# Thirteen warm-up matmuls on the preamble's constant of zeros, in place of ten on a tile that VectorE sets

## The chip, the cores and the metric

The kernel runs on all eight cores of one Trainium2 chip. The cores run the same program, each on its own sequence; they do not talk to each other. A core has engines with a queue of instructions each: TensorE (PE; its weight loads are shown apart as PEld), VectorE (DVE), ScalarE (ACT), GpSimd (POOL), and SyncE (SP), which issues transfers. They run side by side and wait for each other by semaphores. The metric is the device time in microseconds of the slowest core.

## The reference

For each of 8 sequences of 512 tokens with 128 channels, the input is normalised, and an attention layer with 16 heads of 8 channels (with a layer norm of its own) and a gated feed-forward layer are added to it.

```python
xn = _layernorm(x)                                   # over the 128 channels
# attention on xn, with a residual of xn
zn = (xn - mean(xn)) / sqrt(var(xn) + 1e-5) * ln_w + ln_b
q, k, v = split(zn @ W_qkv + b_qkv)                  # 16 heads of 8
attn = softmax(q @ k.T / sqrt(8))
att = xn + concat(attn @ v) @ W_proj + b_proj
# feed-forward on xn, x_prev is xn of the token before
xr, xk = mu_r * xn + (1 - mu_r) * x_prev, mu_k * xn + (1 - mu_k) * x_prev
ffn = sigmoid(xr @ W_r.T) * (square(relu(xk @ W_k.T)) @ W_v.T)
out = x + att + ffn
```

## The kernel before

Core i takes sequence i: 512 tokens in 4 tiles of 128. The order of every engine's work is written out by hand, one function per engine, and each wait is a `wait_ge` on a named semaphore.

Ahead of these functions stands a preamble (line 848 in the profile): GpSimd writes four small constants, among them `const-float32-0.0`, one column of zeros on 128 partitions, and then a barrier lets all engines go.

SyncE and ScalarE then issue the loads: the two halves of z first, then weights and constants. VectorE first sets the tile `warm` (128 by 128) to zero (line 673), then waits for the first half of z (line 677). As each half comes, it computes mean and variance (lines 678 and 681) and `var_eps` (line 683); GpSimd raises that to the power -1/2 (line 314); VectorE forms the normalised tiles `zn` (line 608), two tiles to a half.

TensorE begins with the warm-up: it waits for `warm` (line 509) and does ten matmuls of `warm` with itself (line 504), whose products nobody reads. They go to two banks of PSUM that scores use later. Then, in this order and with nothing that could overtake:

- `turn_zn`: four transposes of zn (line 516), each waiting for its tile
- ScalarE copies each turned half to `zn_T`, with scale and bias (line 352)
- `first_q` and `first_k`: products of zn_T with the weights of q and k of the first heads (line 458)
- the products of v (line 462)
- ScalarE takes the high part `q_hi` (line 358), VectorE `k_hi`, `q_pair`, `k_pair` (lines 622, 614, 626) and puts them in place for the scores (line 633)
- scores by halves (line 417), then 30 steps of scores (line 434), exponentials on ScalarE (line 381) and products with v (line 452), with the jobs of the second heads and of the feed-forward layer in between (`AFTER_STEP`)

At the end the heads are normalised and turned back, the last projection is done (line 462) and the output is stored. A check of the sums of the softmax decides whether an exact path is run; on these inputs it is not.

An fp32 matmul shows as two records in the trace: the ten matmuls are x20 on line 504.

Of the kernel before, what the change touches and what calls it, by code (L numbers as in the profile page):

```python
# [13 lines left out]
P = 128  # L14
# [12 lines left out]
PAIR = 2  # L27
# [13 lines left out]
EXP_SCALE = SCALE / GROW ** 2  # L41
SHIFT = 60.0
DEN_MIN, DEN_MAX = 1e-27, 1e28
WARM_UP = 10
FIRST = 2 * PAIRS


# [14 lines left out]
def build(nc, z, w_all, cols, rows, out):  # L62
    with ExitStack() as ctx:
        def sb(name, shape, dt=F32):
            return ctx.enter_context(nc.sbuf_tensor(name, shape, dt))

        def sem(name):
            return ctx.enter_context(nc.semaphore(name))
# [8 lines left out]
        row_sb = sb("row_sb", [P, 2, D])  # L77

        ident = sb("ident", [P, P])
        warm = sb("warm", [P, P])  # L80
        ones = sb("ones", [P, 1])
        minus_half = sb("minus_half", [P, NT])
        one_minus_mu = sb("one_minus_mu", [P, 2])
# [55 lines left out]
        bank = ctx.enter_context(nc.psum_tensor("bank", [P, 8, T], F32))  # L139
        S, J, O = 0, 4, 6  # L140
# [20 lines left out]
        s_bias = sem("bias_of_q_and_mu_steps_done")  # L161
        s_w_first = sem("weights_of_first_pair_done")
        s_w_second = sem("weights_of_second_pair_done")
        s_warm_in = sem("operand_of_warm_up_set")

        s_bn = sem("bn_stats_done")
        s_mv = sem("mean_var_done")
# [68 lines left out]
        def tile(t):  # L236
            return slice(t * P, (t + 1) * P)
# [168 lines left out]
        def _(pe):  # L406
# [93 lines left out]
                        mm.then_inc(s_v_ffn, 1)  # L500

            def warm_up(times):
                for i in range(times):
                    mm = nc.tensor.matmul(bank[:, S + PAIR + i % PAIR, 0:P], warm[:, :], warm[:, :], start=True, stop=True)  # L504
                return mm


            skips_exact = pe.mark_branch_hint_location()
            pe.wait_ge(s_warm_in, 1)
            warm_up(WARM_UP)  # L510
            pe.wait_ge(s_ident, 2)

# [52 lines left out]
            with nc.body("pe_exact", valid_engines=[mybir.EngineType.PE]):  # L565
                pe.wait_ge(s_y, len(Y_PARTS))
                for e in range(H):
                    g, j = divmod(e, GH)
                    if j == 0:
                        for x, w in enumerate((W_Q, W_K)):  # L570
                            for i in range(GH):
                                at = GH * DH * i + DH * g
                                mm = nc.tensor.matmul(bank[CW * i:CW * i + DH, J + x, :], w_sb[:, w, at:at + DH], zn_T[:, :],
                                                      start=True, stop=True)
# [5 lines left out]
                    for qt in range(NT):  # L580
                        mm = nc.tensor.matmul(bank[:, S + qt, :], x_q[rows_of, tile(qt)], x_k[rows_of, :], start=True,
                                              stop=True)
                    mm.then_inc(s_x_scores, 1)
                    pe.wait_ge(s_x_probs, NT * (e + 1))
                    for qt in range(NT):
                        for kt in range(NT):
                            mm = nc.tensor.transpose(bank[:, O, tile(kt)], probs[:, 0, qt, tile(kt)], ident[:, :])
                        mm.then_inc(s_x_turned, 1)
                        pe.wait_ge(s_x_copied, NT * e + qt + 1)
                        for kt in range(NT):  # L590
                            mm = nc.tensor.matmul(bank[:, O + 1, qt * DH:(qt + 1) * DH], x_probs_T[:, tile(kt)],
                                                  v_sb[:, kt, e, 0:DH], start=kt == 0, stop=kt == NT - 1)
                        mm.then_inc(s_x_pv, 1)
                pe.wait_ge(s_x_heads, H)
                for t in range(NT):
                    mm = nc.tensor.transpose(bank[:, J, tile(t)], x_msa[:, t, :], ident[:, :])
# [8 lines left out]
        def _(dve):  # L605
# [57 lines left out]
            def heads_normed(g, n, blocks):  # L663
# [5 lines left out]
                nc.vector.tensor_tensor(msa[:, blocks, DH * g:DH * (g + 1)], o_T[:, g % 2, blocks, 0:DH],  # L669
                                        rden.unsqueeze(2).to_broadcast([P, blocks.stop - blocks.start, DH]), ALU.mult)\  # L670
                    .then_inc(s_msa, 1)

            nc.vector.memset(warm[:, :], 0.0).then_inc(s_warm_in, 1)  # L673

            for i in range(2):
                dve.wait_ge(s_z[i], 16)
# [178 lines left out]
```

## Time and profile before

| | before |
|---|---|
| median of 3 runs | 53.37 us (53.35 to 53.52) |
| the profiled execution's own time | 53.62 us |
| its span (slowest core) | 51.8 us, cores 50.0 to 51.8 |
| TensorE busy | 43.8 us (85%) |
| ScalarE busy | 35.6 us (69%) |
| VectorE busy | 28.5 us (55%) |
| GpSimd busy | 9.6 us (18%) |

Span is the time from a core's first to its last instruction; the device time is 1.8 us longer. The chain of work that ended last is 40% VectorE, 24% TensorE and 17% ScalarE. In the first 10 us VectorE is idle for 3.0 us until z is there. The busy time of TensorE has the warm-up in it.

### The profile page before, as it was taken

To read this page: it belongs to the slowest core of one execution; us is meant where nothing else is said; L and a number is where in the kernel's file an instruction comes from. 1 tells how busy PE (TensorE), PEld (TensorE's weight loads), DVE (VectorE), ACT (ScalarE), POOL (GpSimd) and SP (SyncE) were. 2 spreads that over 40 slices of the span, in tenths; PEclk is the share of its full clock that TensorE was granted. 3 is DMA by queue.
4 is the path that set the end of the run, shared out by engine and by line. 5 is a ranking of instruction groups with operands and counts; after the bars stand their busy time and mean duration, and the time that the engine had idled before them with its cause. 6 is when DMAs were issued, how large, how long until landed. Compare 5 with 4: busy or idle time off the path is not lost.

```text
span 51.8 us, 861 instructions; the slowest of 8 cores (50.0 to 51.8 us)
## 1 busy us (share of the span) xinstructions
PE 43.8 (85%) x306; PEld 19.7 (38%) x306; DVE 28.5 (55%) x92; ACT 35.6 (69%) x42; POOL 9.6 (18%) x21
## 2 busy tenths in 40 slices
PE   1999589998999878999859999997999889873910
PEld 1999248773422012142041313415151322411600
DVE  1009840299999999898993005900019800059860
ACT  0723053449797999997997789599998999950000
POOL 4951996000004950000000000800000000000000
PEclk9999999999999999999999999999999999999997
DMA  0497200000000000000000000000000000000032
GB/s 0 91 274 190 77 30 0 0 0 0 0 0 6 0 0 13 0 0 0 0 0 0 0 0 0 0 0 0 0 13 6 0 0 0 0 0 0 0 125 77
DMA packets 1156, 1.17 MB, mean 23 GB/s; under 512 B 256, under 2 KB 1024, under 8 KB 1152
## 3 DMA queue, kind: packets, MB, share of 16 engines
q1 hardware_dynamic: 864, 0.98, 7.2%
q10 hardware_dynamic: 288, 0.14, 1.2%
q8 instruction: 2, 0.03, 0.2%
q14 instruction: 2, 0.02, 0.1%
HBM read 0.86 MB, written 0.26 MB: 22 GB/s over the span
## 4 chain that ended last, share of the span: by engine, by line
DVE 40%; PE 24%; ACT 17%; issue 7%; DMA 6%; POOL 1%; DVEq 0%; ACTq 0%; POOLq 0%
ACT probs L381 16%; PE bank L452 9%; DMA z_sb<-z 6%; DVE rows_qk L639 5%; PE bank L458 4%; PE bank L462 4%; PE bank L434 3%; DVE mixed L739 3%; DVE q_st L652 3%; PE bank L491 2%; DVE k_st L655 2%; DVE q_hi L649 2%; DVE k_hi L622 2%; DVE k_st L633 2%; DVE xn L608 2%
## 5 line engine op out<-in xcount | busy, mean ns | idle before, releaser
L381 ACT ACTIVATE probs<-bank 128x1024 f32<-128x1024 f32 x28 | 27.0, 1026 | 2.3 <-PE bank L434 1.9
L452 PE MATMUL bank<-probs,v_sb 128*32 128x512 f32 (+1 forms) x160 | 17.2, 517 | 0.5 <-ACT probs L391 0.3
L434 PE MATMUL bank<-q_st,k_st 32*128 32x512 f16 x60 | 10.6, 385 | 1.2 <-ACT probs L381 1.0
L434 PEld LDWEIGHTS bank<-q_st,k_st 32*128 32x128 f16 x60 | 2.6, 91 | 14.8 <-ACT probs L381 9.3
L452 PEld LDWEIGHTS bank<-probs,v_sb 128*32 128x32 f32 x160 | 3.5, 108 | 5.4 <-issue 2.7
L504 PE MATMUL bank<-warm 128*128 128x128 f32 x20 | 4.6, 429 | 1.0 <-DVE warm L673 1.0
L504 PEld LDWEIGHTS bank<-warm 128*128 128x128 f32 x20 | 4.3, 331 | 1.0 <-DVE warm L673 1.0
L458 PE MATMUL bank<-zn_T,w_first 128*128 128x256 f32 x8 | 3.5, 584 | 0.2 <-ACT zn_T L352 0.2
L338 POOL TENSOR_TENSOR k_act<-k_relu 128x512 f32<-128x512 f32 x1 | 1.0, 1041 | 13.6 <-DVE k_relu L743 13.6
L748 DVE SCALAR_TENSOR_TENSOR ffn<-gate,bank 128x512 f32<-128x512 f32 x1 | 0.7, 687 | 5.0 <-PE bank L462 5.0
L758 DVE STREAM_TRANSPOSE o_T<-bank 128x256 f32<-128x256 f32 x2 | 0.9, 450 | 4.6 <-PE bank L452 4.6
L743 DVE TENSOR_SCALAR k_relu<-bank 128x512 f32<-128x512 f32 x1 | 0.7, 692 | 4.1 <-PE bank L491 4.1
L622 DVE TENSOR_SCALAR k_hi<-bank,col_sb 128x128 f16<-128x128 f32 (+1 forms) x3 | 1.2, 390 | 2.9 <-PE bank L458 2.9
L333 POOL TENSOR_TENSOR y_part<-z_sb,xn 128x512 f32<-128x512 f32 x1 | 1.3, 1283 | 7.7 <-DVE xn L608 7.7
L639 DVE STREAM_SHUFFLE rows_qk<-bank 128x512 int32<-128x512 int32 x4 | 2.7, 732 | 0.0
L678 DVE BATCH_NORM_STATS2 bn<-z_sb 128x6 f32<-128x128 f32 x4 | 1.0, 282 | 3.0 <-DMA z_sb<-z 3.0
L352 ACT ACTIVATE zn_T<-bank,col_sb 128x256 f32<-128x256 f32 x2 | 1.1, 564 | 2.1 <-PE bank L516 2.1
L371 ACT ACTIVATE probs<-bank 128x512 f32<-128x512 f32 x4 | 2.1, 594 | 0.6 <-PE bank L417 0.6
L458 PEld LDWEIGHTS bank<-zn_T,w_first 128*128 128x128 f32 x8 | 2.1, 292 | 0.9 <-issue 0.4
L348 ACT ACT_TABLE_LOAD x1 | 1.3, 1283 | 1.6 <-PEq L848 1.6
L358 ACT ACTIVATE q_hi<-bank,b_q_low,col_sb 128x256 f16<-128x256 f32 x2 | 1.1, 564 | 1.8 <-PE bank L458 1.8
L462 PE MATMUL bank<-w_sb,msa_T 128*128 128x128 f32 x8 | 1.4, 300 | 1.0 <-DVE msa_T L763 0.9
(71 smaller groups left out, 52.1 us busy)
## 6 DMA issues: line engine op xcount, KB each, us to landing
w_sb<-w_all SPq DMA_DIRECT2D x1, 320.0 KB, 4.8
out<-y_sb SPq DMA_DIRECT2D x2, 128.0 KB, 1.7
z_sb<-z ACTq DMA_DIRECT2D x1, 128.0 KB, 3.4
z_sb<-z SPq DMA_DIRECT2D x1, 128.0 KB, 3.2
w_sb<-w_all SPq DMA_DIRECT2D x1, 128.0 KB, 3.3
row_sb<-rows SPq DMA_DIRECT2D x1, 128.0 KB, 5.6
col_sb<-cols ACTq DMA_DIRECT2D x1, 5.5 KB, 3.4
```

Source lines behind the costliest of these rows:

```text
L333: nc.gpsimd.tensor_tensor(y_part[:, :, :], z_sb[:, :, :], xn[:, :, :], ALU.add).then_inc(s_base, 1)
L371: nc.scalar.activation(probs[:, 0, PAIR * pair:PAIR * (pair + 1), half(i)], bank[:, first:first + PAIR, half(i)], ACT.Exp, scale=EXP_SCALE ...
L381: nc.scalar.activation(probs[:, u % SLOTS, heads, :], bank[:, first:first + PAIR, :], ACT.Exp, scale=EXP_SCALE, bias=-SHIFT).then_inc(s_pr ...
L434: mm = nc.tensor.matmul(bank[:, at, :], k_st[own, g, tile(kt)], q_st[own, g, :], start=True, stop=True)
L452: mm = nc.tensor.matmul(bank[CW * j:CW * (j + 1), at, 0:tokens.stop - tokens.start], v_sb[:, kt, GH * g + j, :], probs[:, u % SLOTS, j, to ...
L458: return nc.tensor.matmul(bank[:, at, to], w, zn_T[:, half(i)], start=True, stop=True)
L462: mm = nc.tensor.matmul(bank[:, at, tile(to0 + n)], of[:, tile(t)], w, start=True, stop=True)
L504: mm = nc.tensor.matmul(bank[:, S + PAIR + i % PAIR, 0:P], warm[:, :], warm[:, :], start=True, stop=True)
L622: nc.vector.tensor_scalar(k_hi[:, a:b], k_keys(a, b), low, None, ALU.mult).then_inc(s_k_hi, 1)
L639: nc.vector.stream_shuffle(rows_qk[:, g2, x, :].bitcast(I32), bank[:, JOB_BANK["qk"], :].bitcast(I32), rows_from).then_inc(s_qk_rows, 1)
L652: nc.vector.scalar_tensor_tensor(q_st[:, g, :], q_rows, bias, q_hi[:, :], ALU.add, ALU.subtract)\
L739: nc.vector.scalar_tensor_tensor(mixed[:, i, :], xn_T[:, P:P + T], col_sb[:, C_MU + i:C_MU + i + 1], mix_t[:, i, :], ALU.mult, ALU.add).th ...
```

## The change

The number of warm-up matmuls goes from 10 to 13. Both of their operands are now the constant of zeros of the preamble, read as 128 by 128: one column, read 128 times over (`nc.const_aps.tensor(0.0, [P, P])`). The tile `warm`, VectorE's memset of it, its semaphore and TensorE's wait for it are gone. The constant is written ahead of the opening barrier, so no wait takes the old one's place.

```diff
-WARM_UP = 10
+WARM_UP = 13
...
-        warm = sb("warm", [P, P])
...
-        s_warm_in = sem("operand_of_warm_up_set")
...
             def warm_up(times):
+                zeros = nc.const_aps.tensor(0.0, [P, P])
                 for i in range(times):
-                    mm = nc.tensor.matmul(bank[:, S + PAIR + i % PAIR, 0:P], warm[:, :], warm[:, :], start=True, stop=True)
-                return mm
+                    nc.tensor.matmul(bank[:, S + PAIR + i % PAIR, 0:P], zeros, zeros, start=True, stop=True)
...
             skips_exact = pe.mark_branch_hint_location()
-            pe.wait_ge(s_warm_in, 1)
             warm_up(WARM_UP)
             pe.wait_ge(s_ident, 2)
...
-            nc.vector.memset(warm[:, :], 0.0).then_inc(s_warm_in, 1)
-
             for i in range(2):
                 dve.wait_ge(s_z[i], 16)
```

TensorE at the start of the program before, with the semaphores waited for; `bank` is PSUM, line 516 are the transposes of zn, line 458 the products of q and k, line 462 those of v:

```order
L405 UNCONDITIONAL_BRANCH [waits barrier_Pool_Activation_PE_DVE_SP_release]
L508 BRANCH_PREFETCH_HINT
L504 MATMUL bank<-warm 128x128 [waits operand_of_warm_up_set]
L504 MATMUL bank<-warm 128x128 x9
L516 MATMUL bank<-ident,zn 128x128 [waits zn_tiles_done,ident_steps_done]
L516 MATMUL bank<-ident,zn 128x128 [waits zn_tiles_done] x3
L458 MATMUL bank<-zn_T,w_first 128x256 [waits zn_T_halves_done,weights_of_first_pair_done]
```

and now:

```order
L403 UNCONDITIONAL_BRANCH [waits barrier_Pool_Activation_PE_DVE_SP_release]
L506 BRANCH_PREFETCH_HINT
L503 MATMUL bank<-const-float32-0.0 128x128 x13
L513 MATMUL bank<-ident,zn 128x128 [waits zn_tiles_done,ident_steps_done]
L513 MATMUL bank<-ident,zn 128x128 [waits zn_tiles_done] x3
L456 MATMUL bank<-zn_T,w_first 128x256 [waits zn_T_halves_done,weights_of_first_pair_done]
```

The wait on the first matmul is gone, three matmuls are added, and what stands behind them is unchanged.

VectorE at the start of the program before; `bn` holds the statistics of a tile of z:

```order
L604 UNCONDITIONAL_BRANCH [waits barrier_Pool_Activation_PE_DVE_SP_release]
L673 MEMSET warm 128x128
L678 BN_STATS bn<-z_sb 128x6 [waits z_half0_loaded]
L678 BN_STATS bn<-z_sb 128x6
L681 BN_AGGR mean_var<-bn 128x2 [waits bn_stats_done] x2
```

and now:

```order
L601 UNCONDITIONAL_BRANCH [waits barrier_Pool_Activation_PE_DVE_SP_release]
L673 BN_STATS bn<-z_sb 128x6 [waits z_half0_loaded]
L673 BN_STATS bn<-z_sb 128x6
L676 BN_AGGR mean_var<-bn 128x2 [waits bn_stats_done] x2
L678 TENSOR_SCALAR var_eps<-mean_var 128x2 [waits mean_var_done]
```

The memset is gone, and the wait for z is the first thing that VectorE does.

## Rows read from the trace of the kernel before

**Rows 1.** Spans of all cores, with the mean granted TensorE clock.
```profile
core 0: 51.8 us, clock 0.995
core 1: 50.7 us, clock 1.000
core 2: 51.8 us, clock 0.967
core 3: 50.4 us, clock 0.986
core 4: 51.7 us, clock 0.967
core 5: 50.3 us, clock 0.996
core 6: 50.5 us, clock 0.994
core 7: 50.0 us, clock 1.000
```

**Rows 2.** Timeline, start to 1.1 us, core 0: start us, us, instruction.
```profile
0.82 0.17 DVE L673 MEMSET warm<- 128x128 f32 x1 [0.82 <-PEq L848]
```

**Rows 3.** Timeline of TensorE to 10 us: cores 0 to 7 in turn, idle before in brackets.
```profile
1.04 4.64 PE L504 MATMUL bank<-warm 128*128 128x128 f32 x20 [1.04 <-DVE warm L673]
6.32 1.31 PE L516 MATMUL bank<-ident,zn 128*128 128x128 f32 x4 [0.64 <-DVE zn L608]
7.80 2.47 PE L458 MATMUL bank<-zn_T,w_first 128*128 128x256 f32 x5 [0.16 <-ACT zn_T L352]
...
6.32 1.21 PE L516 MATMUL bank<-ident,zn 128*128 128x128 f32 x4 [0.64 <-DVE zn L608]
...
1.04 3.93 PE L504 MATMUL bank<-warm 128*128 128x128 f32 x20 [1.04 <-DVE warm L673]
6.23 1.21 PE L516 MATMUL bank<-ident,zn 128*128 128x128 f32 x4 [1.25 <-DVE zn L608]
7.53 2.90 PE L458 MATMUL bank<-zn_T,w_first 128*128 128x256 f32 x6
...
6.02 1.17 PE L516 MATMUL bank<-ident,zn 128*128 128x128 f32 x4 [0.80 <-DVE zn L608]
...
6.12 1.17 PE L516 MATMUL bank<-ident,zn 128*128 128x128 f32 x4 [1.11 <-DVE zn L608]
...
5.98 1.21 PE L516 MATMUL bank<-ident,zn 128*128 128x128 f32 x4 [0.30 <-DVE zn L608]
...
6.14 1.21 PE L516 MATMUL bank<-ident,zn 128*128 128x128 f32 x4 [0.47 <-DVE zn L608]
...
1.04 4.63 PE L504 MATMUL bank<-warm 128*128 128x128 f32 x20 [1.04 <-DVE warm L673]
5.67 1.21 PE L516 MATMUL bank<-ident,zn 128*128 128x128 f32 x4
6.98 1.53 PE L458 MATMUL bank<-zn_T,w_first 128*128 128x256 f32 x6
8.35 1.05 PE L462 MATMUL bank<-w_sb,zn_T 128*128 128x128 f32 x8
```

**Rows 4.** Line 504, core 0, then core 2: duration ns min/median/max, first and last start.
```profile
L504 PE MATMUL bank<-warm x20: 421/421/579, 1.0 to 5.3; 128*128 128x128 f32 x20
...
L504 PE MATMUL bank<-warm x20: 274/421/582, 1.0 to 4.7; 128*128 128x128 f32 x20
```

**Rows 5.** TensorE, core 2, one stretch: length, busy (count), granted clock, DMA share, GB/s.
```profile
7.50:10.30 2.80, 2.77 (x7) 0.50 0.02 3
```

**Rows 6.** Chain that ended last, core 0, in order of time: start, us.
```profile
7.09 0.57 ACT zn_T L352
7.80 2.06 PE bank L458 x4
9.98 0.35 DVE k_hi L622
```

## The prediction

> **What bounds the kernel now.** I read the spans of all cores first, because the time is that of the slowest of eight. [Rows 1] gives 50.0 to 51.8 us, in two groups: cores 0, 2 and 4 at 51.7 to 51.8, the other five at 50.0 to 50.7. They run one program on equal shapes, so the question is what the three have in common.
>
> Then TensorE in the first 10 us of every core. [Rows 3] has three pieces a core: the warm-up (line 504), the transposes of zn (line 516), and the first products of q and k (line 458). Subtract the start of the transposes from the span. Cores 1, 3, 5, 6, 7: 50.7 - 6.32, 50.4 - 6.02, 50.3 - 5.98, 50.5 - 6.14, 50.0 - 5.67, that is 44.3 to 44.4 each. Cores 0, 2, 4: 51.8 - 6.32, 51.8 - 6.23, 51.7 - 6.12, that is 45.5 to 45.6. So a core's span is the moment at which its transposes start plus 44.35 us, and three cores pay 1.15 to 1.2 us more.
>
> [Rows 3] shows where. On core 7 six records of line 458 take 1.53 us; on core 0 five take 2.47, on core 2 six take 2.90. The clock tells why: on core 2 the granted clock is 0.50, the lower level of 1.2 GHz, from 7.5 to 10.3 us [rows 5]. Core 4 has core 2's mean clock of 0.967 [rows 1] and the same excess. Core 0's mean clock of 0.995 doesn't show the same, though its warm-up has the records of the lower level [rows 4]; so there the durations decide, and five records at 0.49 us each are as slow as core 2's. So all three slow cores run the first products at 1.2 GHz. The chain of waits of core 0 has these products whole: 2.06 us of line 458 between ScalarE's zn_T and VectorE's k_hi [rows 6]. Core 2's six records take 2.90 us where core 7's take 1.53, so 0.23 more each: some 0.9 us on the four of the chain, and the rest of the 1.15 in what runs behind them before the clock is back.
>
> There are two ways into it. The warm-up's records take 421 ns at the lower level and 274 at the higher [rows 4]. Core 0 stayed low through its whole warm-up (4.64 us), sat idle for 0.64 us, and was still low in the products: the clock rose too late. Core 2's rose while the warm-up ran, so it was through after 3.93 us, at 4.97; it then idled 1.25 us until zn came, did the transposes, and fell back. Core 4 idled 1.11 us and fell too. Core 3 idled 0.80 us and kept the clock, core 7 did not idle [rows 3].
>
> **What the change does, step by step.**
>
> Start: TensorE waited for VectorE's memset, 0.82 to 0.99 us, and began at 1.04 [rows 2, 3]. The operand is now written ahead of the opening barrier. VectorE's first instruction behind that barrier starts at 0.82, so the start moves by 0 to 0.22 us; TensorE has a branch hint to pass too, and I take the middle, 0.11: a start at 0.93. VectorE's memset stood ahead of its wait for z and hid in it, so its loss is worth nothing on VectorE.
>
> Length: three more fp32 matmuls are six more records. Records overlap: (4.64 - 0.42) / 19 is 0.222 us from start to start with the slow first step in it, 0.42 / 2 is 0.21 without. Six cost 6 x 0.213 = 1.28 us at 1.2 GHz, and about 0.65 at 2.4 GHz. If the clock stays low throughout, the last record ends at 0.93 + 4.64 + 1.28 = 6.85, and what is behind it can start 0.21 before, at 6.64. If the clock rises at about 4.1 as on core 2, the end is 4.97 + 0.65 less some 0.06 of the earlier start, so 5.56. A cost that was hidden thus comes out: zn was ready between 5.67 and 6.32 [rows 3], and the transposes are queued behind the warm-up. On a core whose clock rises late they now start at up to 6.64, 0.3 to 0.97 late, and all that follows moves with them, as the constant 44.35 shows.
>
> Gain: a core like 2 or 4 idles 6.23 - 5.56 = 0.67 us in place of 1.25. That is below the 0.80 of core 3, which kept the clock. A core like 0 has no idle time left between warm-up and transposes: it is at work from 0.93 us to the end of the transposes near 7.3, where core 1, with the same gap of 0.64 as core 0, already had its clock in time. So I expect that both ways into the slow products close, and each closed one is worth 1.15 us on its core.
>
> Sum: the slowest core is then no longer one with slow products but the one whose transposes start last. Lower bound 6.32 (latest zn of the rows), upper bound 6.64, or 6.85 if nothing overlaps. Five of the eight warm-ups (cores 0, 1, 5, 6, 7; start of the transposes less the idle time is 5.67 or 5.68 on each) had their last record start at 5.26 without a rise; with a rise just after that the longer warm-up ends near 5.26 + (6.64 - 5.26) / 2 = 5.95, without one at 6.64. So their like now ends between 5.95 and 6.64, and of eight draws the last lies near the end: I take 6.60. 6.60 + 44.35 = 50.95, and 0.05 for transposes that may start slow, gives 51.0 against 51.8, so -0.8 us. The profiled execution took 53.62 for a span of 51.8, 1.8 outside of it: 52.8 by its measure. It lies 0.25 above the median of 53.37; part of that is a late zn on a slow core (6.32 where such cores have 6.12 to 6.32), which no longer sets the end, so I take off 0.2: **52.6 us**. With the bounds 6.32 and 6.85 this case alone covers 52.3 to 52.9.
>
> A rule on the overlap: on core 7 the products of v (line 462) start at 8.35 while line 458's run until 6.98 + 1.53 = 8.51 [rows 3], so the next group begins before the last record's end. "TensorE: Matmul & The Clock Gate" of the Trainium skill (Part 2) says that TensorE pulls weight loads ahead of matmuls in flight, but keeps the matmuls in order. By it the transposes start at 6.64 and not 6.85, and they cannot overtake the warm-up; the trace agrees on the first. Without the pull the sum would be 0.2 higher.
>
> **Rivals.**
>
> Some core still runs slow products (the clock falls back in the gap, or rises too late, on at least one of eight). For it: cores 0 and 1 have the same gap and different clocks, so the gap doesn't decide alone, and one core suffices. Against it: every gap that remains is shorter than one that was survived. Its price: 6.2 + 45.5 = 51.7, nearly the span before; on the median's scale 53.2 to 53.4. No change.
>
> In this the same skill page (Part 1) says that how many matmuls run cold varies from run to run of one kernel; the trace agrees in that eight cores rose at different times. By it the slow core need not be the same one twice, and this rival would show as a larger spread.
>
> Slower: the clock of a core like 0 still rises only after the products, and its warm-up ends at 6.64 to 6.85 in place of freeing TensorE at 5.5. Place: transposes on such a core. Price: 6.64 + 45.5 = 52.15, or 52.35, against 51.8: +0.35 to +0.55, so 53.7 to 53.9. It decides from the point at which one core is both late in rising and past its zn. For it: core 0 shows that 4.64 us of warm-up and the transposes were not enough. Against: that core had a hole of 0.64 us, which the longer warm-up fills.
>
> The change doesn't do what it says: reading one column 128 times over is slower than reading a tile, or TensorE starts no earlier. No row shows such a read. If the start stays at 1.04, everything is 0.11 later: 52.7. If records took longer than 421 ns the case turns into the slower rival. I hold that inside the others.
>
> **How the numbers follow.** Forecast (both ways into slow products closed) 0.79; a slow core remains, little change 0.13; slower 0.08. About 0.3% (0.16 us) is what a measurement of this kernel can tell from no change: the limits are 53.21 and 53.53. A little of the second case falls below 53.21: faster 0.80, same 0.12, slower 0.08. Range: from 52.3 up to 53.3, which takes in the forecast's bounds and half of the second case.
>
> **What would show each step.** TensorE's first record near 0.93; 26 records of the warm-up, 421 ns at the lower level; warm-up ends from 5.5 to 6.85, differing by core; transposes straight behind it on the late cores, after 6.4 on at least one; line 458's records near 0.38 us on every core, and no core at 0.50 between 7.5 and 10.3. Span less transposes' start near 44.35 on all cores. The prediction is wrong if any core keeps 45.5, or if the products behind the transposes are delayed more than the transposes.

## The result, and the profile after

| | before | with the change |
|---|---|---|
| median | 53.45 us (53.35 to 53.55, 4 runs) | 52.84 us (52.82 to 52.87, 4 runs) |
| profiled execution | 53.62 us | 52.87 us |
| span of the slowest core | 51.8 us | 51.1 us |
| span of the fastest core | 50.0 us | 50.3 us |

The ratio is 0.9887, 95% interval 0.9863 to 0.991: the change takes off 0.6 us, 1.1%. The forecast was 52.6, the range 52.3 to 53.3.

Two executions behind the experiments below are left out (one of the kernel before, one with thirteen), because the four cores of one die ran in them at a mean clock of 0.84 to 0.92 and they took 56.3 and 55.6 us; every other one is counted, since a slow core is the effect that is looked for.

The spans of all cores after the change, with the mean granted clock, answer to [rows 1]:

```profile
core 0: 50.7 us, clock 0.998
core 1: 50.6 us, clock 0.999
core 2: 50.3 us, clock 0.985
core 3: 50.3 us, clock 0.987
core 4: 50.7 us, clock 0.984
core 5: 51.1 us, clock 1.000
core 6: 50.7 us, clock 0.999
core 7: 50.7 us, clock 1.000
```

Before, the cores stood in two groups 1 us apart. Now there is one group, and the slowest core is 0.7 us faster. Nothing is to be read from the fastest core, 50.0 before and 50.3 here: in the other three executions of the changed kernel it took 49.9, 50.1 and 50.1 us.

TensorE in its first 10 us on cores 0, 2 and 5 in turn (timeline: start, us, instruction, count, idle before it), against [rows 3]. Line 503 is the warm-up, 513 the transposes of zn, 456 the first products of q and k:

```profile
0.96 5.62 PE L503 MATMUL bank<-const-float32-0.0 128*128 128x128 f32 x26 [0.96 <-PEq L843]
6.42 0.87 PE L513 MATMUL bank<-ident,zn 128*128 128x128 f32 x4
7.62 1.53 PE L456 MATMUL bank<-zn_T,w_first 128*128 128x256 f32 x6 [0.32 <-ACT zn_T L350]
...
0.96 4.78 PE L503 MATMUL bank<-const-float32-0.0 128*128 128x128 f32 x26 [0.96 <-PEq L843]
5.96 1.21 PE L513 MATMUL bank<-ident,zn 128*128 128x128 f32 x4 [0.22 <-DVE zn L605]
7.27 1.53 PE L456 MATMUL bank<-zn_T,w_first 128*128 128x256 f32 x6
...
0.96 5.90 PE L503 MATMUL bank<-const-float32-0.0 128*128 128x128 f32 x26 [0.96 <-PEq L843]
6.66 0.80 PE L513 MATMUL bank<-ident,zn 128*128 128x128 f32 x4
8.06 1.53 PE L456 MATMUL bank<-zn_T,w_first 128*128 128x256 f32 x6 [0.60 <-ACT zn_T L350]
```

Three things are to be seen. The six records of the first products take 1.53 us on each of these cores (on all eight, in fact), where those of cores 0, 2 and 4 of before took 2.79, 2.90 and 2.76 us (the row of core 0 in [rows 3] has only five records and 2.47 us, because that timeline stops at 10 us). The warm-up ends at very different times, 5.74 on core 2 and 6.86 on core 5, because the clock rose at different moments. And on cores 0 and 5 no idle time stands ahead of the transposes: zn waits for the warm-up now.

The granted clock does not settle this by itself. In the stretch in which core 2 of before had 0.50 [rows 5], the products (line 456 alone) have 1.00 on cores 2 and 5; but core 0 of before, whose products took 2.79 us, has 1.00 there as well. The rows are core 2 and core 5 after, then core 0 before, line 458 (length, TensorE busy, weight loads busy, clock, DMA share, GB/s; on core 2 the stretch takes in a later record of the line):

```profile
7.50:10.30 2.80, 1.43 (x7) 0.92 (x7) 1.00 0.00 0
...
7.50:10.30 2.80, 1.53 (x6) 1.06 (x6) 1.00 0.00 0
...
7.50:10.30 2.80, 2.50 (x6) 1.83 (x6) 1.00 0.00 0
```

What tells the level is how long the products take.

And the chain that ended last on core 5, its longest pieces up to the first products (start, us):

```profile
0.96 5.90 PE bank L503 x26
6.87 0.39 PE bank L513 x2
7.35 0.58 ACT zn_T L350
8.06 1.12 PE bank L456 x4
```

In [rows 6] the four records of the first products held 2.06 us of the chain; here it is 1.12. In exchange the chain now begins with the warm-up itself, 5.90 us of matmuls whose products nobody reads. Before, on core 0, it began with the load of z:

```profile
0.73 3.22 DMA z_sb<-z
```

### The profile page after: what moved, and what is told of

The parts are those of the page before. It is cut to its first block, busy times and chain, and to the rows that moved or that the text cites. A ratio compares the mean times of both kernels' runs of the same rounds, so it can differ in the third digit from the quotient of the medians.

```text
span 51.1 us, 872 instructions; the slowest of 8 cores (50.3 to 51.1 us)
## 1 busy us (share of the span) xinstructions
PE 43.2 (85%) x312; PEld 19.9 (39%) x312; DVE 28.3 (55%) x91; ACT 35.5 (70%) x42; POOL 9.6 (19%) x21
## 4 chain that ended last, share of the span: by engine, by line
DVE 38%; PE 33%; ACT 18%; issue 7%; DVEq 0%; ACTq 0%
ACT probs L379 16%; PE bank L503 12%; PE bank L450 9%; DVE rows_qk L636 5%; PE bank L460 4%; PE bank L432 3%; DVE mixed L734 3%; DVE q_st L649 3%; PE bank L489 2%; DVE k_st L652 2%; PE bank L456 2%; DVE q_hi L646 2%; DVE k_hi L619 2%; DVE k_st L630 2%; DVE xn L605 2%
## 5 line engine op out<-in xcount | busy, mean ns | idle before, releaser
L503 PE MATMUL bank<-const-float32-0.0 128*128 128x128 f32 x26 | 5.9, 427 | 1.0 <-PEq L843 1.0
L503 PEld LDWEIGHTS bank<-const-float32-0.0 128*128 128x128 f32 x26 | 5.6, 331 | 1.0 <-issue 1.0
L456 PE MATMUL bank<-zn_T,w_first 128*128 128x256 f32 x8 | 2.2, 401 | 0.6 <-ACT zn_T L350 0.6
L656 DVE STREAM_TRANSPOSE o_T<-bank 128x512 f32<-128x512 f32 x3 | 2.1, 707 | 0.0
L460 PE MATMUL bank<-w_sb,mixed 128*128 128x128 f32 x8 | 1.4, 300 | 0.7 <-DVE mixed L734 0.7
```

The source lines that it names most:

```text
L456: return nc.tensor.matmul(bank[:, at, to], w, zn_T[:, half(i)], start=True, stop=True)
L460: mm = nc.tensor.matmul(bank[:, at, tile(to0 + n)], of[:, tile(t)], w, start=True, stop=True)
L503: nc.tensor.matmul(bank[:, S + PAIR + i % PAIR, 0:P], zeros, zeros, start=True, stop=True)
L656: nc.vector.transpose(o_T[:, g % 2, :, :].rearrange("p b c -> p (b c)"), bank[:, O + g % 2, :])\
```

## The experiments

They ran in three sets on one chip, each beside the kernel before; whether the comparison above ran on the same chip is not on record. In these sets the kernel before is more uneven than in its four executions above: 52.23 to 55.0 us over 56 executions. The reason is the effect itself. An execution in which no core is slow (by the measure below) takes 52.5 us (16 of 56), one in which at least one is takes 53.9 (40 of 56).

Each execution gives eight spans and eight mean clocks. I call a core slow whose span is over 51.45 us. In the kernel before, these cores are of two kinds, as the forecast had it. In 55 of 448 the mean clock is 0.963 to 0.967, as on cores 2 and 4 of [rows 1] (the clock rose, fell back at about the start of the products and rose again behind them). In 21 of 448 it is 0.99 or more, as on core 0 of [rows 1] (the clock rose only at the end of the products, and the column shows nothing of it). Most executions have no trace; for them the kind is read from span and mean clock alone.

| warm-up | executions | median us | slow, fell back | slow, rose late |
|---|---|---|---|---|
| 10, tile and wait (before) | 56 | 53.75 | 55 of 448 | 21 of 448 |
| 10, no wait | 7 | 53.90 | 6 of 56 | 5 of 56 |
| 10, no wait, begun at 1.6 us | 6 | 52.73 | 1 of 48 | 0 of 48 |
| 11, no wait | 12 | 52.71 | 3 of 96 | 1 of 96 |
| 11, no wait, and two fillers | 12 | 52.67 | 0 of 96 | 1 of 96 (mean clock 0.989) |
| 12, no wait | 18 | 52.66 | 0 of 144 | 0 of 144 |
| 13, no wait (the change) | 17 | 52.84 | 0 of 136 | 0 of 136 |
| 13, tile and wait | 4 | 52.96 | 0 of 32 | 0 of 32 |
| 16, no wait | 4 | 53.42 | 0 of 32 | 4 of 32 over 51.45, see below |
| 12, no wait, hint behind | 6 | 52.73 | 0 of 48 | 0 of 48 |
| none | 2 | 54.29 | see below | see below |

**The change again, as yardstick.** No edit.

> The changed kernel once more, as the yardstick for the three beside it. Both theories: 52.84 us, no core with slow first products, slowest transposes of zn start near 6.6 us.

52.82 us (52.60 to 52.94, 12 executions), no slow core in 96. Against the kernel before, all executions of both, that is -0.9 us. The executions of the kernel before without a slow core, 52.53 us, are 0.3 us faster than the median of the change. So the change buys evenness and pays for it about 0.3 us where no core would have been slow.

**One half of the change alone: no wait, but ten.**

```diff
-WARM_UP = 13
+WARM_UP = 10
```

> The change without its three more matmuls: ten on the constant, without the wait. Theory A: one to four of eight cores run the first products at 1.2 GHz in every execution, spans of these 45.5 us behind their transposes, time 53.3 to 53.4, as before. Theory B (the earlier start and the missing wait bring the gain): 52.84.

53.90 us, 6 of 7 executions with a slow core. The median is where the kernel before has it (the 95% interval of the difference of medians, by resampling, is -0.39 to 0.39). Theory B, that the missing wait and the constant bring the gain, has fallen. Theory A had put the time at 53.3 to 53.4, which is 0.5 us too low; the core shown here has a late zn (6.62 us) on top of its slow products. Core 3 of the profiled execution shows the slow kind in which the clock rises late, with nothing changed but the operand and the start:

```profile
0.96 4.62 PE L503 MATMUL bank<-const-float32-0.0 128*128 128x128 f32 x20 [0.96 <-PEq L843]
6.62 1.36 PE L513 MATMUL bank<-ident,zn 128*128 128x128 f32 x4 [1.03 <-DVE zn L605]
8.09 2.60 PE L456 MATMUL bank<-zn_T,w_first 128*128 128x256 f32 x6
```

2.60 us for six records that take 1.53 at 2.4 GHz. Its span is 52.1 us, 45.5 behind its transposes, and the other seven cores of this execution have 50.0 to 50.6:

```profile
core 2: 50.0 us, clock 1.000
core 3: 52.1 us, clock 0.992
core 4: 50.6 us, clock 1.000
```

**The other half alone: thirteen, with tile and wait.** In the kernel before:

```diff
-WARM_UP = 10
+WARM_UP = 13
```

> The kernel before with thirteen warm-up matmuls: VectorE's tile and TensorE's wait for it are kept. Theory A (the count closes both ways into slow first products): no core above 51.25 us of span, the latest transposes 0.08 later than with the change, 52.9 us. Theory B (the missing wait or the constant operand brings the gain): slow cores as before, 53.4 to 53.9.

52.96 us, no slow core in 32 (the slowest has 51.3, just over the 51.25 expected), where the share of the kernel before would give five or six. None of the four executions has a slow core; at 16 in 56, that would come about by chance 7 times in 1000. So the count alone does it. The medians are 0.12 us apart, and the warm-up starts 0.08 later (1.04 against 0.96), but the 95% interval of that difference (by resampling, -0.01 to 0.39) takes in zero: what the wait costs is not shown. Core 0 (timeline, line 504 is the warm-up and 516 the transposes):

```profile
1.04 5.79 PE L504 MATMUL bank<-warm 128*128 128x128 f32 x26 [1.04 <-DVE warm L673]
6.67 0.73 PE L516 MATMUL bank<-ident,zn 128*128 128x128 f32 x4
```

The records of the tile and of the constant take the same 421 ns at the lower level ([rows 4], and core 5 after the change), so reading one column 128 times over costs nothing here:

```profile
L503 PE MATMUL bank<-const-float32-0.0 x26: 421/421/568, 1.0 to 6.4; 128*128 128x128 f32 x26
```

**Eleven and twelve.**

> Eleven warm-up matmuls on the constant, no wait. Theory A: the warm-up ends at 6.0 at the latest, so zn sets the start of the transposes on every core (5.9 to 6.35), and the time is 52.5 us in executions without a slow core and 53.3 in those with one; I expect a slow core in about half of them, and a wider spread than with thirteen. Theory B: 52.84.

52.71 us, but 3 of 12 executions at 53.8 to 54.1, with 4 slow cores in 96. I had expected one in half of the executions, and 53.3 us for them; it was a quarter, and they are slower than that.

> Twelve warm-up matmuls on the constant, no wait. Theory A (the gain is that no core runs the first products at 1.2 GHz, and the longer warm-up costs its own length on cores whose clock rises late): if twelve still keep every core at the higher level, the latest transposes move from 6.66 to about 6.35, where zn is the limit, so 52.6 us; if one core of eight misses, its span is its transposes' start plus 45.5 and the time about 53.3. Theory B (the gain comes from the earlier start and the missing wait, the count is of no account): 52.84 as with thirteen.

52.66 us, no slow core in 96: twelve suffice here, and are ahead of the 52.82 of thirteen.

**Twelve and thirteen once more.**

> Twelve warm-up matmuls once more, beside thirteen. Theory A with its tail: no slow core in 96, median 0.1 to 0.2 us below thirteen, 52.66 us. If the difference of the first pair was chance: equal to thirteen.

> The changed kernel as the yardstick beside them: 52.82 us, no slow core in 96.

52.69 against 52.97 in this set. Both sets together: twelve 52.66 (18 executions), thirteen 52.84 (17), difference -0.19 us, 95% interval -0.33 to -0.01 by resampling. No slow core in 144 of the one and 136 of the other. One core with twelve reached 51.3 and one with thirteen 51.4 us, at mean clocks of 0.992 and 0.999; those executions had no profile, so what they waited for stays open.

**Sixteen, for the price of the tail.**

> Sixteen warm-up matmuls, no wait. Theory A with its tail (what the warm-up runs beyond zn is paid in full): on a core whose clock rises at 6.9 the warm-up ends near 7.4, so the slowest span is 7.4 + 44.35 = 51.8 and the time 53.6, with no core's first products slow. Rival (the warm-up's end doesn't matter once every core is warm): 52.8.

53.42 us. The profiled execution's core 3, whose clock rose before the warm-up's end, and core 0 behind it:

```profile
0.96 6.35 PE L503 MATMUL bank<-const-float32-0.0 128*128 128x128 f32 x32 [0.96 <-PEq L843]
7.15 0.60 PE L513 MATMUL bank<-ident,zn 128*128 128x128 f32 x4
8.35 1.53 PE L456 MATMUL bank<-zn_T,w_first 128*128 128x256 f32 x6 [0.60 <-ACT zn_T L350]
...
0.95 5.56 PE L503 MATMUL bank<-const-float32-0.0 128*128 128x128 f32 x32 [0.95 <-PEq L843]
6.35 1.10 PE L513 MATMUL bank<-ident,zn 128*128 128x128 f32 x4
```

The products run at full clock (1.53 us), and yet core 3's span is 51.4: 7.15 + 44.2. All eight cores of this execution show products of 1.53 us. Four cores of the other three executions lie over 51.45 (51.6 to 51.8, mean clock 0.996 or 0.997). They have no trace: a start at 7.25 to 7.45 would give these spans and so would slow products, and which it was stays open. Three matmuls beyond thirteen cost 0.58 us on the median (95% interval by resampling 0.30 to 0.76), 0.19 each; of this the profiled execution shows 0.49, from a start at 6.66 to one at 7.15. The rival, that the end of the warm-up doesn't matter, has fallen. I had put 53.6, with a clock rising at 6.9 on some core; in the profiled execution the latest warm-up ended at 7.31.

**No warm-up at all.**

> No warm-up at all. Theory A: the transposes start when zn is ready, every core runs them and the first products at 1.2 GHz, and pays 1.15 us or somewhat more if the clock rises later than 10.9: spans of 51.7 to 52.8, time 53.8 to 54.5. Rival (the warm-up is worth nothing beyond the order of things): 52.5, as the executions of the kernel before in which no core is slow.

54.29 us (two executions), with spans of 51.2 to 52.7. Core 3, then core 4, and their spans:

```profile
5.79 1.35 PE L513 MATMUL bank<-ident,zn 128*128 128x128 f32 x4 [5.79 <-DVE zn L605]
7.26 2.90 PE L456 MATMUL bank<-zn_T,w_first 128*128 128x256 f32 x6
9.96 1.29 PE L460 MATMUL bank<-w_sb,zn_T 128*128 128x128 f32 x8
...
5.57 1.36 PE L513 MATMUL bank<-ident,zn 128*128 128x128 f32 x4 [5.57 <-DVE zn L605]
7.05 2.90 PE L456 MATMUL bank<-zn_T,w_first 128*128 128x256 f32 x6
9.74 1.91 PE L460 MATMUL bank<-w_sb,zn_T 128*128 128x128 f32 x8
```

```profile
core 3: 51.4 us, clock 1.000
core 4: 52.1 us, clock 1.000
```

Core 3's products take 2.90 us, as those of core 2 of before did [rows 3], and its span is 5.79 + 45.6. Five of the eight cores pay that much, 1.2 to 1.3 us. The other three pay more: cores 6, 2 and 4 end 45.8, 46.0 and 46.5 us behind their transposes. On core 4 the products of v behind (line 460) are slow too, 1.91 us where they take 1.05 at the higher level. So the price is that of all the work that runs before the clock rises, as the expectation had allowed. Core 4 had the earliest zn of the eight and still ended within 0.1 us of the slowest core. The mean clock of 1.000 beside 2.90 us shows again that the clock column can read full while the work runs at the lower level.

**Does the idle time make the clock fall back, or the number of matmuls?** Ten, begun behind GpSimd's small constants:

```diff
+            pe.wait_ge(s_const, 3)
             warm_up(WARM_UP)
```

> Ten warm-up matmuls on the constant, begun only when GpSimd has set its small constants, at about 1.6 us instead of 0.96: the same work on TensorE, 0.65 us nearer to the transposes. Theory A1 (cores with a mean clock of 0.967 fall back because of the idle time between warm-up and transposes): of these there were 30 of 232 cores in the kernel before, 6 of 56 with ten and no wait; now at most 3 of 96. Theory A2 (it is the number of matmuls alone that counts, wherever they stand): 10 to 13 of 96, as with ten begun early. Cores whose clock rises only behind the products (mean clock 0.99 and more, span over 51.25) stay by both at about 3 to 9 in 100. Time 52.5 without a slow core, 53.8 with one.

1 slow core in 48 (begun early: 11 of 56; before: 76 of 448), median 52.73. Core 0 of the profiled execution:

```profile
1.63 4.63 PE L503 MATMUL bank<-const-float32-0.0 128*128 128x128 f32 x20 [1.63 <-POOL ones L306]
6.06 1.06 PE L514 MATMUL bank<-ident,zn 128*128 128x128 f32 x4
```

The same twenty records in the same 4.63 us, moved 0.67 us towards the transposes, and the median is near that of twelve matmuls. The number of matmuls alone does not decide. With as many falls as ten begun early had (6 of 56), one or none in 48 would come up about 3 times in 100, so theory A2 is unlikely, though the eight cores of an execution are hardly eight free draws. I had expected the late-rising kind to stay; none was seen in 48, where 21 of 448 would give two, so that is open. Two cores of the profiled execution come near it: on cores 0 and 2 the six products take 1.69 us, the first of them still at the lower level. With six executions the share itself is loosely known.

The length of the idle time alone does not decide either. In the profiled execution of the yardstick above, with thirteen matmuls, core 3 has a late zn and is idle for 1.14 us, a little longer than core 4 of before, which was idle for 1.11 [rows 3] and fell back. Core 3 keeps the clock; the products of core 4 of before stand behind it:

```profile
0.95 4.54 PE L503 MATMUL bank<-const-float32-0.0 128*128 128x128 f32 x26 [0.95 <-PEq L843]
6.63 1.20 PE L513 MATMUL bank<-ident,zn 128*128 128x128 f32 x4 [1.14 <-DVE zn L605]
7.93 1.53 PE L456 MATMUL bank<-zn_T,w_first 128*128 128x256 f32 x6
...
7.43 2.76 PE L458 MATMUL bank<-zn_T,w_first 128*128 128x256 f32 x6
```

So more matmuls, or the same ones nearer to the transposes, take the slow cores away; by what rule the clock falls back is not shown.

**Fillers in the holes.** Eleven, and one more matmul behind each pair of transposes:

```diff
             turn_zn(0)
+            warm_up(1)
             turn_zn(1)
+            warm_up(1)
```

> Eleven warm-up matmuls, no wait, and one more behind each pair of the transposes of zn, where TensorE waits for VectorE or ScalarE. Theory A: the transposes start when zn is ready on every core, the fillers lie in holes of 0.1 to 0.6 us, and the slow cores that eleven left over (4 of 96) go or get fewer: 52.5 to 52.6 us. Rival: a filler of 0.22 to 0.43 us is longer than its hole and delays the chain on every core: 52.8; or slow cores remain: 53.8 in some executions.

52.67 us, one slow core in 96 against four of eleven alone. That is too few to call it better, and the median is that of twelve. The transposes start when zn is ready (6.69 us on core 4 of the profiled execution, whose span is 51.1), so a late zn is the limit there:

```profile
0.96 4.30 PE L503 MATMUL bank<-const-float32-0.0 128*128 128x128 f32 x22 [0.96 <-PEq L845]
6.69 0.49 PE L513 MATMUL bank<-ident,zn 128*128 128x128 f32 x2 [1.43 <-DVE zn L607]
7.02 0.39 PE L503 MATMUL bank<-const-float32-0.0 128*128 128x128 f32 x2
```

**The branch hint behind the warm-up.** Twelve:

```diff
-            skips_exact = pe.mark_branch_hint_location()
             warm_up(WARM_UP)
+            skips_exact = pe.mark_branch_hint_location()
```

> Twelve warm-up matmuls, no wait, and TensorE's branch hint issued behind the warm-up instead of ahead of it. If the hint is what holds the first matmul until 0.96 us, it now starts near 0.87 and the median is 0 to 0.09 us below that of twelve beside it; if not, no difference. No slow core, 52.6 us.

```profile
0.76 5.46 PE L503 MATMUL bank<-const-float32-0.0 128*128 128x128 f32 x24 [0.76 <-PEq L843]
```

The first matmul does start earlier, at 0.76 instead of 0.96, more than expected. The time is 52.73 beside 52.69: nothing that six executions of each can show. An earlier start only helps where the warm-up's end is the limit. In this profiled execution the slowest core waits for a late zn (transposes at 6.38 us on core 4); in those of twelve with the hint ahead, the slowest core waits for the warm-up (6.46 and 6.24 us). So some gain was to be had there, and why the medians show none stays open.

## Why the prediction was right, and where it was off

**Where the loss sat: held.** A core's span was to be its transposes' start plus 44.35. With the change it is 44.4 on core 5 (51.1 - 6.66), 44.3 on cores 0 and 2 (50.7 - 6.42, 50.3 - 5.96), and no core keeps 45.5. Over the profiled executions of all kernels with a warm-up, cores whose products took 1.53 to 1.69 us end 44.2 to 44.7 behind their transposes' start, and the four whose products took 2.60 to 2.90 end 45.5 to 45.6 behind it.

**Both ways into the slow products close: held, but one of its reasons is not borne out.** No slow core in the four executions of the comparison, and none in 136 in the experiments. The experiments add the proof of cause: the count alone does it, the missing wait with ten does not, and the same ten matmuls placed later do most of it, as far as six executions tell. The reason given for the falling kind was a gap below the 0.80 us that core 3 had survived. In the profiled execution of the comparison the longest gap was 0.42 us, so there it held; but with thirteen matmuls a gap of 1.14 us was survived too, in the experiments. So thirteen do not keep every gap short, and still no core fell back.

**The start: held in size.** 0.96 where 0.93 was forecast. The branch hint was named as one more thing on the way, and moving it shows 0.2 us behind it.

**The tail: held.** The warm-up was to end between 5.5 and 6.85, the slowest transposes to start at 6.60; it was 5.74 to 6.86, and 6.66. The overlap held too: on core 5 the transposes start 0.20 before the last record's end. The prediction laid this to weight loads that are pulled ahead. The overlap does not show that, since records within the warm-up overlap by as much: they are 421 ns long and start some 0.21 us apart. What bears on it is the weight load of the transposes, on core 5:

```profile
6.45 0.78 PEld L513 LDWEIGHTS bank<-ident,zn 128*128 128x128 f32 x4
```

The Trainium skill ("TensorE: Matmul & The Clock Gate", Part 2) says that TensorE pulls weight loads ahead of matmuls in flight and keeps the matmuls in order. The trace agrees: this load starts at 6.45, while the last warm-up matmul runs until 6.86, and the transposes start at 6.66, behind it in order. With sixteen the same tail costs 0.58 us more.

**The step that was off: from the span to the median.** The span was forecast at 51.0 and came to 51.1, the profiled execution at 52.8 and came to 52.87. Then I took off 0.2 because the profiled execution of before lay 0.25 above its median. This was the error: that distance most likely was the unevenness of the kernel before (its other executions in that comparison have no core spans, so it is not shown), and the changed kernel has 52.82 to 52.87 over four runs with nothing to take off. The term is mis-sized by 0.2 us, and it makes the forecast of -0.8 the measured -0.6. The reasoning ("no longer sets the end") was the very reason not to subtract.

**What the forecast did not see.** The kernel before is a mixture. I read eight cores of one execution, three of them slow, and took that for the rule. In the experiments 17 in 100 cores were slow (76 of 448), and 16 of 56 executions had none. Such an execution is 0.3 us faster than the change. The rival "slower" with a core both late and slow did not come up once in 136 cores. The Trainium skill ("TensorE: Matmul & The Clock Gate", Part 1) says that the number of matmuls at the lower clock varies between runs of one kernel. The trace shows how wide that is between the cores of one execution: the same warm-up took 4.78 to 5.90 us.

**Better than thirteen:** twelve, at 52.66 against 52.84, with an interval that only just leaves out zero. It gives back most of the tail, since a matmul is 0.2 us at the higher level and 0.4 at the lower.

## What to carry to other kernels

When the time is that of the slowest of several equal cores, compare cores before engines: subtract the moment of one common instruction from each span, and what remains names the cores that pay and how much. A warm-up is worth what its end is worth. It has to reach the first real matmul, and every matmul beyond that is paid in full. Ten matmuls placed later did nearly as well here as twelve, as far as six executions tell, so try to place it late before making it long, and count slow cores over many executions before choosing.

## What the runs showed of the hardware

- The clock can fall from 2.4 to 1.2 GHz after little idle time: core 2 of before was idle for 1.25 us, did its transposes and was at 0.50 from 7.5 us [rows 3, 5]. The length of the idle time alone doesn't decide: core 4 of before was idle for 1.11 us and its products took 2.76 us, and core 3 of an execution with thirteen was idle for 1.14 us and its products took 1.53.
- At 1.2 GHz six records of the first products take 2.90 us, at 2.4 GHz 1.53. A core so affected behind a warm-up ends 1.15 to 1.25 us later; without a warm-up it was 1.2 to 2.2 us, as on some cores the products of v behind were slow too (1.91 us in place of 1.05).
- The granted clock in these profiles can read 1.00 while the work runs at the lower level: 1.000 beside products of 2.90 us. On core 2 of before it reads 1.00 from 1 to 4 us, beside warm-up records of 421 ns, and shows the lower level only from the fall at 7.5. Up to the first fall that it shows, only durations tell the level.
- An operand that reads one column 128 times over is as fast as a tile, 421 ns a record for both.
- TensorE's branch hint ahead of the first matmul delays it by 0.2 us: it starts at 0.96 us with the hint ahead and at 0.76 with the hint behind the warm-up.
